# The first half of a base product in the place of ten spare matmuls

## The chip, the cores and the metric

The kernel runs on all 8 cores of one Trainium2 chip. Two cores share one of the four sequences of 512 tokens, and no core waits for another. A run's time is that of the slowest core, in microseconds (us); what is quoted of a kernel is the median of several runs. The engines of a core are TensorE (PE, with its weight loads as PEld), VectorE (DVE), ScalarE (ACT), GpSimd (POOL) and SyncE (SP), which here only issues transfers. They meet at semaphores.

## What is computed

Six blocks, one after the other, each with a layer norm in front and a residual sum behind:

```python
x = x + 0.5 * _L0_ffn_ref(_layernorm(x), ...)       # a_: LoRA experts, top-1 of 8
x = x + _L0_attn_ref(_layernorm(x), ...)            # m_: 32 heads, one key/value head, ALiBi
x = x + 0.5 * _L0_ffn_ref(_layernorm(x), ...)       # b_: as a_
x = x + 0.5 * _L1_ffn_ref(_layernorm(x), ...)       # c_: the block of this change
x = x + _L1_attn_ref(_layernorm(x), ...)            # h_: 32 heads with own keys and values
x = x + 0.5 * _L1_ffn_ref(_layernorm(x), ...)       # d_: as c_

# _L1_ffn_ref
y = jnp.einsum('bth,oh->bto', x, W_base) + b_base               # the base product
z = jnp.einsum('bth,erh->bter', x, A)                           # low rank, 4 experts of rank 8
logits = (jnp.einsum('bth,eh->bte', x, router_W) + router_b)[..., active]
alpha = jax.nn.softmax(jnp.log(prior + EPS) + logits / GAMMA, axis=-1)
return y + jnp.einsum('bteo,bte->bto', contribs, alpha)         # contribs: z by Bm, times SCALING
```

The block c_ works on 512 tokens with 512 features.

## The kernel before

The 512 tokens of a core are four tiles of 128. They go through the blocks between the two attentions in two groups: A is tiles 0 and 1, B is tiles 2 and 3 (`GROUPS`). Each engine runs its own program, and all of them walk through the same written order of steps: `MIDDLE` (L302) lists the steps that each group passes, and the string `MIDDLE_ORDER` (L71) says which group takes its next step. `merged` (L81) turns both into one sequence. PE (L733), ACT (L910 in its part) and DVE (L1233) read it, and an engine that has nothing to do in a step passes over it. So an exchange of two letters in the string moves work on every engine that has a part in the two steps.

For c_ the steps of a group, with what each engine does in them, are:

- `ln`: DVE (`norm`, L933) makes the layer norm of both tiles, nine short operations each, and writes `xhat`.
- `T`: PE (`turn_rows`, L423) waits for `xhat` of the tile and turns it in four transposes of 128x128 into the bank `Y[t]`. ACT (`take_rows`, L762) copies the bank to `act_high`, rounded, and DVE (`low_rows`, L969) writes what the rounding left to `act_low`.
- `z`: PE (`low_rank`, L451) waits for both parts and multiplies by the low-rank and router weights: 12 matmuls a tile (4 chunks, 3 products of high and low parts) with only 36 columns each, into `Z[t]`. DVE (`logits`, L1006) takes the logits, ACT (`exp_logits`, L781) their exponentials.
- `base`: PE (`base`, L459) multiplies by `W_base`, 12 matmuls a tile with 512 columns, into `Y[t]`, whose transposed rows have been read by then. The sum is left open. For tile 0 it first waits for the split of `w_base` on POOL. On DVE this step is `mix` (L1016): softmax weights times z, into `wz`.
- `turn`: PE (`turn_mixed`, L464) transposes `wz`, ACT copies it to `wzT`.
- `experts`: PE (`experts`, L469) adds the expert product to the open sum in `Y[t]`; DVE adds half of it to `x`.

The next layer norm (`q_`) follows, then its transposes and the value and key projections of the second attention.

The order around the change is, before: z of A, T of B, base of A, turn of A, z of B, experts of A, base of B, `q_` norm of A.

`keep_busy` (L416) issues spare matmuls of 128x512 bf16 into the bank `Z[3]`, whose results nobody reads. The table `BUSY` (L74) says ahead of which step and tile and how many. They stand ahead of the wait of the step: six ahead of T of tile 0, eight ahead of z of tile 0, ten ahead of T of tile 2, two ahead of z of tile 2.

Of the kernel before, what the change touches and what calls it, by code (L numbers as in the profile page):

```python
# [63 lines left out]
GROUPS = [(0, 1), (2, 3)]  # L64
# [3 lines left out]
OTHERS = {"s": "select", "p": "pick", "c": "cut", "k": "project", "n": "rest"}  # L68
START_ORDER = "AABABBAAABcABBskB"
START_PE = "AABABBAAABBcABskB"  # L70
MIDDLE_ORDER = "nAABABABBAAABBABABAABABABABBABkB"  # L71
LAST_ORDER = "nAABABABABABBAB"

BUSY = {("b_", "T", 0): 6, ("c_", "T", 0): 6, ("c_", "T", 2): 10, ("c_", "z", 0): 8, ("c_", "z", 2): 2,  # L74
        ("d_", "T", 1): 6, ("d_", "z", 0): 4}

FFN0 = ("ln", "T", "up", "turn", "down")
# [3 lines left out]
def merged(steps, groups, order):  # L81


    at = {g: iter(steps) for g in "AB"}
    for g in order:
        if g in at:
            yield next(at[g]), groups["AB".index(g)]
        else:
            yield (OTHERS[g], ""), ()
# [45 lines left out]
def macaron(nc, w, out):  # L135
# [20 lines left out]
    with ctx:  # L156
# [34 lines left out]
        def shared(first, then):  # L191

            made = []
            sizes = [sum((2 if t == BF16 else 4) * int(np.prod(s[1:])) for _, s, t in each) for each in (first, then)]
            with ExitStack() as c:
                made.append([sb(n, s, t, c) for n, s, t in first])
            with ExitStack() as c:
                made.append([sb(n, s, t, c) for n, s, t in then])
            sb(first[0][0] + "_place", [P, max(sizes) // 4])
            return made  # L200
# [82 lines left out]
        def nth(tag, t):  # L283

            return t + 1 + (QT if tag in ("b_", "d_", "q_") else 0)
# [23 lines left out]
        def tile_of(t):  # L309
            return slice(t * P, (t + 1) * P)  # L310
# [85 lines left out]
        with nc.Block() as block:  # L396
            @block.tensor
            def _(pe):
                def products(dst, factors, start=True, stop=True):

                    for i, (a, b) in enumerate(factors):
                        last = pe.matmul(dst, a, b, start=start and i == 0, stop=stop and i == len(factors) - 1)  # L402
                    return last

                def thrice(a, b, chunks=range(KC)):

                    found = []
                    for k in chunks:
                        (ah, al_), (bh, bl) = a(k), b(k)
                        found += [(ah, bh), (ah, bl), (al_, bh)]  # L410
                    return found

                def act_cols(cols):
                    return lambda k: (act_high[:, k, cols], act_low[:, k, cols])

                def keep_busy(count):  # L416


                    for _ in range(count):
                        pe.matmul(Z[3].rearrange("p (k q) -> p k q", q=P), identb[:],  # L420
                                  identb[:].unsqueeze(1).broadcast_to([P, 512 // P, P]), start=True, stop=True)

                def turn_rows(tag, t):  # L423
                    s = F[tag]
                    keep_busy(BUSY.get((tag, "T", t), 0))
                    pe.wait_ge(s["xhat"], nth(tag, t))
                    for k in range(KC):
                        last = pe.transpose(Y[t][:, k * P:(k + 1) * P], xhat[:, t, k * P:(k + 1) * P], ident[:])  # L428
                    last.then_inc(s["xt_ready"], 1)
# [21 lines left out]
                def low_rank(tag, t):  # L451
                    s = F[tag]
                    keep_busy(BUSY.get((tag, "z", t), 0))
                    pe.wait_ge(s["xt_high"], nth(tag, t))
# [4 lines left out]
                def base(tag, t):  # L459
                    if tag == "c_" and t == 0:  # L460
                        pe.wait_ge(split1, SPLIT_AT["w_base"])
                    products(Y[t][:], thrice(act_cols(tile_of(t)), lambda k: (w_base[0][:, k, :], w_base[1][:, k, :])), stop=False)
# [20 lines left out]
                def output(at, t, chunks):  # L483
                    s, weights = AT[at.tag], w_o1 if at.own_k else w_o0

                    pe.wait_ge(s["norm_done"], chunks[-1] + 1 + (t if chunks[-1] == CHUNKS - 1 else 0))
                    if chunks[0] == 0:
                        if t == QT - 1:
                            pe.wait_ge(s["o_done"], UNITS)
                        if t == 0:  # L490
                            for item in at.items[-TURNS:]:
                                item_read(pe, at, item)
                            if at.own_k:
                                pe.wait_ge(cut_in["w_o1"], 2 * KC * 16)
                            else:
                                pe.wait_ge(high0, 3)
                                pe.wait_ge(low0, 2 + CHUNKS)
                    last = products(Y[t][:], thrice(act_cols(tile_of(t)), lambda k: (weights[0][:, k, :], weights[1][:, k, :]), chunks),
                                    start=chunks[0] == 0, stop=chunks[-1] == CHUNKS - 1)
                    if chunks[-1] == CHUNKS - 1:  # L500
                        last.then_inc(s["out_done"], 1)
# [3 lines left out]
                def step(tag, name, tiles):  # L505
                    for t in tiles:
                        if name == "turn":
                            (turn_gated if tag in ("a_", "b_") else turn_mixed)(tag, t)
                        elif name == "out":
                            output(ATT0 if tag == "m_" else ATT1, t, range(CHUNKS - 1, CHUNKS))  # L510
                        elif name in run:
                            run[name](tag, t)

                def project(at, i, kind, c, tokens=slice(0, SEQ)):

                    s = AT[at.tag]
                    cols = slice(c * P, (c + 1) * P)
                    if not at.own_k:
                        weights = w_kv0 if kind == "K" else w_q0
                        cols = slice(0, KV_COLS) if kind == "K" else cols  # L520
                    else:
                        weights = w_k1 if kind == "K" else w_q1
                    if at.own_k and kind == "Q":
                        moving = lambda k: tuple(a[:, k, :].rearrange("p (t q) -> p t q", q=P)[:, :, 0:OWN] for a in (act_high, act_low))
                        tokens = slice(0, at.queries)
                    else:
                        moving = lambda k: (act_high[:, k, tokens], act_low[:, k, tokens])
                    if at.own_k and i in BANK_BEFORE1:
                        pe.wait_ge(s["rest_done"], BANK_BEFORE1[i] + 1)
                    last = products(head_bank(at, i)[0:cols.stop - cols.start, tokens],  # L530
                                    thrice(lambda k: (weights[0][:, k, cols], weights[1][:, k, cols]), moving))
                    if tokens.stop == (at.queries if kind == "Q" else SEQ):
                        last.then_inc(s["proj"], 1)
# [197 lines left out]

                first_half = slice(0, len(GROUPS[0]) * P)
                for (tag, name), tiles in merged(MIDDLE, GROUPS, MIDDLE_ORDER):  # L733
                    step(tag, name, tiles)
                    if tag == "project":
                        pe.wait_ge(split1, SPLIT_AT["w_k1"])
                        pe.wait_ge(F["q_"]["xt_high"], nth("q_", GROUPS[0][-1]))
                        pe.wait_ge(F["q_"]["xt_low"], nth("q_", GROUPS[0][-1]))
                        for i in EARLY_KEYS:
                            project(ATT1, i, *HEAD1[i], first_half)  # L740
# [20 lines left out]
            def _(act):  # L761
# [27 lines left out]
                def step(tag, name, tiles):  # L789
                    for t in tiles:  # L790
                        if name in run:
                            run[name](tag, t)
# [116 lines left out]
                units(ATT0)  # L909
                for (tag, name), tiles in merged(MIDDLE, GROUPS, MIDDLE_ORDER):  # L910
                    step(tag, name, tiles)
# [14 lines left out]
            def _(dve):  # L926
# [305 lines left out]
                units(ATT0)  # L1232
                for (tag, name), tiles in merged(MIDDLE, GROUPS, MIDDLE_ORDER):  # L1233
                    if tag == "rest":
# [308 lines left out]
```

## Time and profile before

| | us |
|---|---|
| median of 3 runs | 349.84 (348.99 to 350.39) |
| the profiled execution | 353.32 |
| its span, first to last instruction, on core 7, the slowest | 351.2 |
| spans of the 8 cores | 341.1 to 351.2 |
| mean granted TensorE clock of the 8 cores | 0.913 to 0.942 |
| PE busy | 295.4 (84% of the span) |
| DVE, ACT, POOL busy | 217.0, 126.8, 91.7 |

Busy time is the sum of an engine's instructions. The granted clock is 1.00 at the full rate of TensorE and 0.50 at half of it. The chain of waits follows the work that ended last back from the end of the kernel; its 3.3% of "issue" is time in which the engine waited for nothing that the profile shows. The block of this change runs from about 182 to 218 us of the span.

### The profile page before, as it was taken

Reading aid. Unit: us, or ns where it says so; the run is one execution under the profiler, and the core shown is the slowest. Engines: PE = TensorE matmul, PEld = TensorE weight load, DVE = VectorE, ACT = ScalarE, POOL = GpSimd, SP = SyncE. Lnnn points to the kernel's source line nnn. Section 1 sums busy time; section 2 is a strip of 40 time slices with the busy share of each in tenths; the row PEclk is TensorE's granted clock in tenths of the full one; section 3 lists DMA queues with packets and bytes.
Section 4 is the critical chain, followed back from the end, with each engine's and each line's share of the span. In section 5 each row is a group of like instructions: output and inputs, shape, how many; then the busy total and the mean of one; then the engine's idle time right before and its main releaser. Section 6 shows DMA issues by size and latency. Waiting matters only on the chain.

```text
span 351.2 us, 5412 instructions; the slowest of 8 cores (341.1 to 351.2 us)
## 1 busy us (share of the span) xinstructions
PE 295.4 (84%) x1934; PEld 178.5 (51%) x1934; DVE 217.0 (62%) x632; ACT 126.8 (36%) x226; POOL 91.7 (26%) x168
## 2 busy tenths in 40 slices
PE   1959896899798699799689999998849888969596
PEld 1739862343233233257456766887524444536273
DVE  5797858766687548135979245515756685731732
ACT  1251492464455355621121111226563433532010
POOL 1230000975755646564200000007302210000000
PEclk9987988799899989999999869999969998978878
DMA  6850043136264534410520010105312542200001
GB/s 175 248 165 2 2 135 102 61 96 217 78 215 122 184 105 141 148 64 1 208 60 3 0 29 2 30 2 160 121 55 67 151 153 72 86 25 2 0 1 60
DMA packets 22404, 31.16 MB, mean 89 GB/s; under 512 B 6175, under 2 KB 14396, under 8 KB 22115
## 3 DMA queue, kind: packets, MB, share of 16 engines
q1 hardware_dynamic: 18249, 18.23, 17.5%
q0 software_dynamic: 4128, 12.59, 11.1%
q8 instruction: 15, 0.25, 0.3%
q14 instruction: 12, 0.10, 0.1%
HBM read 15.74 MB, written 4.99 MB: 59 GB/s over the span
## 4 chain that ended last, share of the span: by engine, by line
PE 55%; DVE 26%; DMA 7%; ACT 5%; SPq 4%; issue 3%; ACTq 0%; DVEq 0%
PE Y L402 15%; DVE neg_max L1074 11%; PE S L402 9%; DMA Qs<-nm_rows 5%; PE Y L602 5%; PE Y L549 4%; PE S L586 4%; PE S L420 3%; PE S L578 3%; SPq L388 2%; PE Y L551 2%; PE Y L472 2%; PE Y L428 2%; DMA x<-in_x 2%; DVE ln_stats L952 2%
## 5 line engine op out<-in xcount | busy, mean ns | idle before, releaser
L1074 DVE TENSOR_REDUCE neg_max<-Y 128x1 f32<-128x512 f32 (+3 forms) x136 | 81.1, 653 | 39.5 <-PE Y L551 39.2
L856 ACT ACTIVATE probs<-S 128x1024 f32<-128x1024 f32 (+1 forms) x80 | 62.0, 805 | 31.4 <-PE S L580 14.2
L388 POOL DMA_DIRECT2D Ks<-k_parts x32 | 16.3, 516 | 96.0 <-DVE k_parts L1063 74.3
L602 PE MATMUL Y<-probs,vv 128*32 128x128 f32 (+5 forms) x512 | 39.9, 387 | 1.6 <-ACT probs L856 1.2
L586 PE MATMUL S<-Qs,k_all 105*128 105x512 bf16 x80 | 30.1, 411 | 5.1 <-DMA Qs<-nm_rows 4.2
L549 PE MATMUL Y<-k_all,Qs 102*128 102x128 bf16 (+3 forms) x128 | 30.7, 322 | 1.6 <-DVE neg_max L1074 1.2
L428 PE MATMUL Y<-ident,xhat 128*128 128x128 f32 x88 | 13.0, 292 | 15.9 <-DVE xhat L966 15.9
L549 PE MATMUL Y<-Ks,Qs 102*128 102x256 bf16 (+1 forms) x64 | 19.0, 346 | 7.1 <-DVE neg_max L1074 5.7
L586 PEld LDWEIGHTS S<-Qs,k_all 105*128 105x128 bf16 x80 | 8.2, 102 | 28.7 <-ACT probs L856 11.5
L551 PE MATMUL Y<-causal,identb 128*128 128x128 bf16 (+2 forms) x88 | 22.7, 258 | 0.0
L578 PE MATMUL S<-Qs,Ks 105*128 105x256 bf16 (+3 forms) x128 | 17.3, 262 | 4.4 <-DMA Qs<-nm_rows 4.4
L549 PEld LDWEIGHTS Y<-k_all,Qs 102*128 102x128 bf16 x128 | 12.1, 104 | 17.4 <-DVE neg_max L1074 6.3
L428 PEld LDWEIGHTS Y<-ident,xhat 128*128 128x128 f32 x88 | 10.6, 151 | 19.8 <-DVE xhat L966 11.3
L602 PEld LDWEIGHTS Y<-probs,vv 128*32 128x32 f32 x512 | 10.2, 109 | 18.2 <-ACT probs L856 9.7
L975 DVE TENSOR_TENSOR act_low<-Y,act_high 128x512 fp32r<-128x512 f32 x14 | 9.1, 686 | 15.9 <-ACT act_high L765 15.9
L848 ACT CAST nm_rows<-Y 48x128 bf16<-48x128 f32 (+1 forms) x16 | 4.1, 257 | 38.3 <-PE Y L561 38.3
L870 ACT COPY o_raw<-Y 128x512 f32<-128x512 f32 (+1 forms) x16 | 7.7, 479 | 27.6 <-PE Y L602 27.6
L551 PE MATMUL Y<-causal_own,identb 128*128 128x256 bf16 (+1 forms) x48 | 15.4, 321 | 0.0
L765 ACT CAST act_high<-Y 128x512 fp32r<-128x512 f32 x14 | 7.6, 591 | 21.4 <-PE Y L428 21.3
L952 DVE BATCH_NORM_STATS2 ln_stats<-x 128x6 f32<-128x512 f32 x20 | 12.9, 682 | 3.0 <-DMA x<-in_x 3.0
L578 PEld LDWEIGHTS S<-Qs,Ks 105*128 105x128 bf16 x128 | 9.1, 107 | 10.6 <-DMA Qs<-nm_rows 4.9
L420 PE MATMUL S<-identb 128*128 128x512 bf16 x42 | 14.0, 486 | 0.0
(237 smaller groups left out, 656.9 us busy)
## 6 DMA issues: line engine op xcount, KB each, us to landing
Qs<-q_parts SPq DMA_DIRECT2D x32, 96.0 KB, 2.1
Ks<-k_parts POOLq DMA_DIRECT2D x32, 96.0 KB, 2.2
Qs<-q_parts SPq DMA_DIRECT2D x32, 48.0 KB, 1.9
x<-in_x SPq DMA_DIRECT2D x4, 256.0 KB, 4.6
w_q<-in_wq SPq DMA_DIRECT2D x1, 1024.0 KB, 12.1
w_o<-in_wo SPq DMA_DIRECT2D x1, 1024.0 KB, 8.0
staged<-in_w_q POOLq DMA_DIRECT2D x2, 512.0 KB, 4.3
staged<-in_w_v POOLq DMA_DIRECT2D x2, 512.0 KB, 5.1
```

The lines of the kernel that those rows point to most:

```text
L388: eng.dma_start(stack[0:SLOPE0, n % STACKS, j, :], slots[(n % 2) * UH + j::CH]).then_inc(out_sem, 16)
L402: last = pe.matmul(dst, a, b, start=start and i == 0, stop=stop and i == len(factors) - 1)
L420: pe.matmul(Z[3].rearrange("p (k q) -> p k q", q=P), identb[:], identb[:].unsqueeze(1).broadcast_to([P, 512 // P, P]), start=True, stop=True)
L428: last = pe.transpose(Y[t][:, k * P:(k + 1) * P], xhat[:, t, k * P:(k + 1) * P], ident[:])
L549: pe.matmul(view[:, i, :], queries(at, n)[0:MAX0, j, tile_of(qt)], keys(at, n, j, MAX0, slice(0, wide)), start=i == 0, stop=False)
L551: pe.matmul(view[:, :, wide - masked:wide], identb[:], mask[:].unsqueeze(1).broadcast_to([P, len(heads), masked]), start=False, stop=True) ...
L578: pe.matmul(bank[:, b, :], keys(at, n, j, USED, tile_of(kt)), queries(at, n)[:, j, kt * at.width:at.queries], start=b == 0, stop=False)
L586: last = pe.matmul(bank, keys(at, n, 0, USED, tile_of(kt)), queries(at, n)[:, :, tile_of(qt)], start=True, stop=qt != kt)
L602: last = pe.matmul(pO[32 * j:32 * (j + 1), kt * at.width:at.queries], v, probs_for(at, kt, j), start=kt == 0, stop=kt == QT - 1)
L856: act.activation(probs_of(at, kt, members), scores_view(at, i), ACT.Exp, scale=SCORE_SCALE).then_inc(s["exp_done"], 1)
L952: return dve.bn_stats(stats[:, t, :], x_of(tag)[:, t, :])
L1074: dve.tensor_reduce(neg_max[:, qt, heads[0]:heads[0] + m], turning[at.at[item] % 3][:, 0:m * wide].rearrange("p (h k) -> p h k", h=m), AX. ...
```

## The change

In the shared order the step "base of A" moves ahead of "T of B". PE reads the two in a way of its own: base product of tile 0, transposes of tiles 2 and 3, base product of tile 1. The step T of B is then passed over on PE, as it is done already. Two entries of `BUSY` go: the ten spare matmuls ahead of T of tile 2 and the two ahead of z of tile 2. On DVE `mix` of A now stands ahead of `low_rows` of B. ACT has no part in the step base, so its order stays as it was.

```diff
-MIDDLE_ORDER = "nAABABABBAAABBABABAABABABABBABkB"
+MIDDLE_ORDER = "nAABABABBAAABBABAABABABABABBABkB"
 LAST_ORDER = "nAABABABABABBAB"
 
-BUSY = {("b_", "T", 0): 6, ("c_", "T", 0): 6, ("c_", "T", 2): 10, ("c_", "z", 0): 8, ("c_", "z", 2): 2,
+BUSY = {("b_", "T", 0): 6, ("c_", "T", 0): 6, ("c_", "z", 0): 8,
         ("d_", "T", 1): 6, ("d_", "z", 0): 4}
...
                 for (tag, name), tiles in merged(MIDDLE, GROUPS, MIDDLE_ORDER):
-                    step(tag, name, tiles)
+                    if (tag, name) == ("c_", "base") and tiles == GROUPS[0]:
+                        base(tag, tiles[0])
+                        for t in GROUPS[1]:
+                            turn_rows(tag, t)
+                        base(tag, tiles[1])
+                    elif (tag, name, tiles) != ("c_", "T", GROUPS[1]):
+                        step(tag, name, tiles)
```

## Rows read from the trace of the kernel before

**Rows 1.** Spans and mean granted clock of the cores.

```profile
core 2: 341.1 us, clock 0.942
...
core 7: 351.2 us, clock 0.914
```

**Rows 2.** Chain of waits, core 7, 180 to 240 us: start us, us, what (x count).

```profile
188.74 2.59 PE S L402 x24
191.32 3.87 PE S L420 x10
195.19 0.87 PE Y L428 x8
196.07 5.57 PE Y L402 x24
201.64 0.22 PE S L467 x2
201.86 0.43 PE S L420 x2
202.29 2.58 PE S L402 x24
204.88 3.27 PE Y L472 x4
208.15 7.61 PE Y L402 x24
...
215.98 0.87 PE Y L428 x8
```

**Rows 3.** Stretches of core 7: us, busy time (x instructions) by engine, PEclk, DMA share, GB/s.

```profile
191.20:195.20 4.00, 4.00 (x14) 1.60 (x14) 1.62 (x10) 0.67 (x4) 0.00 (x0) 0.57 0.01 2
195.20:201.00 5.80, 5.80 (x30) 4.85 (x29) 1.98 (x8) 1.08 (x2) 0.00 (x0) 1.00 0.00 0
...
205.00:208.00 3.00, 3.00 (x4) 0.76 (x3) 0.96 (x4) 0.67 (x4) 0.00 (x0) 0.55 0.00 0
```

**Rows 4.** Chain of waits, core 2, 176 to 236 us.

```profile
187.41 2.18 PE S L420 x10
...
199.28 1.91 PE Y L472 x4
201.19 5.77 PE Y L402 x24
```

**Rows 5.** Chain of waits, core 1, 176 to 236 us.

```profile
187.69 2.18 PE S L420 x10
...
202.43 7.97 PE Y L402 x24
```

**Rows 6.** Order of time on PE, core 7: start us, us, instruction.

```profile
209.10 0.63 PE L402 MATMUL Y<-w_base_high,act_low 128*128 128x512 f32 x1
209.53 0.63 PE L402 MATMUL Y<-w_base_high,act_high 128*128 128x512 f32 x1
```

**Rows 7.** Order of time on DVE, core 7.

```profile
191.50 1.00 DVE L966 TENSOR_SCALAR xhat<-x,ln_mean_var,ln_y 128x512 f32<-128x512 f32 x2
...
196.29 1.29 DVE L975 TENSOR_TENSOR act_low<-Y,act_high 128x512 fp32r<-128x512 f32 x2 [3.46 <-ACT act_high L765]
...
197.95 0.32 DVE L1028 TENSOR_TENSOR wz<-S,al 128x32 f32<-128x32 f32 x2
...
208.19 0.69 DVE L1004 SCALAR_TENSOR_TENSOR x<-Y,x 128x512 f32<-128x512 f32 x1 [1.01 <-PE Y L472]
...
212.37 1.00 DVE L966 TENSOR_SCALAR xhat<-x,ln_mean_var,ln_y 128x512 f32<-128x512 f32 x2
```

**Rows 8.** Order of time on ACT, core 7.

```profile
193.28 0.18 ACT L784 ACTIVATION_READ_ACCUMULATOR ex<-lg,nm 128x1 f32 x1
195.67 1.08 ACT L765 CAST act_high<-Y 128x512 fp32r<-128x512 f32 x2 [2.21 <-PE Y L428]
```

**Rows 9.** Order of time on POOL, core 7.

```profile
160.39 2.80 POOL L1273 TENSOR_TENSOR w_base_low<-staged,w_base_high 128x256 fp32r<-128x256 f32 x4
```


## The prediction

> **What bounds the kernel now.** I read four views. First the spans of the cores [rows 1]: they differ by 10.1 us (341.1 to 351.2) although all cores run the same program, and the fastest has the highest mean clock. So a part of the time depends on what clock TensorE is granted, and this part is not the same on every core. Second the chain of waits through the block c_ [rows 2]: from 188.74 to beyond 215.98 each piece is PE, and each begins where the last one ends. Nothing that PE does there waits for another engine, so in this stretch the work of PE is the time, and the spare matmuls (S L420) stand in the chain with 3.87 us for ten and 0.43 us for two. Third the stretches with the granted clock [rows 3]: PE is busy for all of 191.2 to 195.2 and of 205 to 208, yet the clock is 0.57 and 0.55 there, that is mostly the lower of the two levels (1.2 GHz for 2.4), and 1.00 from 195.2 to 201. Fourth the same chain on two other cores [rows 4, 5], which tells what the pieces cost where the clock stays up.
>
> What PE did before each fall is z: 24 matmuls of 36 columns in 2.59 us. After z of A the clock fell on core 7, not on cores 1 and 2. After z of B it fell on cores 7 and 1 and not on core 2 (experts of A 3.27 us on core 7, 1.91 on core 2; base of B 7.61 and 7.97 for 5.77) [rows 2, 4, 5].
>
> **What goes: twelve spare matmuls.** At the full clock the ten cost 2.18 us on cores 1 and 2 [rows 4, 5] and the two cost 0.43 on core 7 [rows 2]: 2.61 us, all in the chain. On core 7 the ten took 3.87, as most of them ran at the low clock. The difference, 3.87 - 2.18 = 1.69, is the price of the low stretch and not of the spare matmuls: whatever runs in those same microseconds pays it, and after the change this is the base product of tile 0. So I take 2.61 on core 7 too. The upper bound is that the low stretch goes with them: 3.87 + 0.43 = 4.30. The lower bound of this term by itself is 2.61; what the clock may take back comes below.
>
> **What moves: the base product of tile 0.** Half of the 24 matmuls in 5.57 us [rows 2] is 12 x 0.232 = 2.79 us. It is paid once before and once after, so moving it costs nothing while the clock is the same. At the low clock the matmuls of this kind start 0.43 us apart (209.10 and 209.53) [rows 6], so a half would take 12 x 0.43 = 5.2 us; that is what the new place costs at worst, 2.4 us more.
>
> *Its own waits.* z of A has waited for both parts of tiles 0 and 1, so the rows of these tiles are there and their banks are read. The split of w_base on POOL ends at 163.2 [rows 9], 28 us before 191.32. Without that cover POOL would be the bound; it is far away.
>
> *Transposes of tiles 2 and 3.* They wait for xhat, which DVE has at 192.0 and 192.5 [rows 7]. PE comes to them at 191.32 + 2.79 = 194.11. The base product covers the wait with 1.6 us to spare; with nothing in this place PE would have stood for up to about 0.7 us.
>
> *z of B* waits for both parts of tile 2, then 3. By the old distances: transposes end at 194.11 + 0.87 = 194.98; ACT began act_high 0.39 before the old end of the transposes (195.67 against 196.06) and DVE ended act_low 1.52 after it (196.29 + 1.29 = 197.58) [rows 2, 7, 8]. So act_low is complete at 196.50. PE goes on with the base product of tile 1 to 197.77 and the transposes of wz to 197.99. Slack 1.5 us, where it was 201.86 - 197.58 = 4.3.
>
> *mix of A ahead of low_rows of B on DVE.* The new wait is for the exponentials, which end at 193.46 [rows 8]. Queued behind it on DVE is low_rows of B, for which z of B waits. mix took 0.69 us (from the end of act_low at 197.58 to 198.27, the end of wz) [rows 7], so it is over at about 194.2, about 1.0 us before act_high of tile 2 can be there (194.59 + 0.6). It delays nothing, and wz stands 3.5 us before its transposes at 197.77. If the exponentials came 1 us late, low_rows would begin to be pushed, and only after 1.5 us more would PE feel it.
>
> *The next stage.* The norm for q_ begins with the second sum of x, right behind the experts of A (208.19 against 208.15), and has the first xhat 4.7 us later and the second at 213.37 [rows 7]. PE comes to its transposes after base of B and two small transposes: 5.77 + 0.22 = 6.0 us at the full clock [rows 2, 4]. This slack of 1.3 us isn't touched, since mix of B, the norm and base of B keep their order. Everything behind it hangs on values made here, none on a time that stays put, so what is won goes on to the end. The transfers of x into x_own start earlier by the same amount and meet nothing new.
>
> **The clock.** What the trace can't show is whether the lower level comes more or less often. Two things change ahead of z of B. Before it stood 5.57 us of 512-column matmuls and two spare ones; now 2.79 us of them, behind 0.87 us of transposes. Behind z of A a base product stands instead of spare matmuls; both have 512 columns, and the ten last 2.18 us, the product 2.79. The first speaks for a lower clock at z of B, the second slightly for a higher one at z of A. One fall like that at 191 costs 1.69 us, and one more on each core that ends last would leave 2.61 - 1.69 = 0.9. One less would make it 4.3. I take zero, as z of B already brings the clock down on cores 1 and 7.
>
> PE was busy for 4.00 of 4.00 us where the clock was 0.57 [rows 3], so unbroken work didn't hold it. The Trainium skill (TensorE: Matmul & The Clock Gate, "Why this matters for your kernels") asks for no pauses of more than about 3 us between matmuls. By that rule alone the twelve spare ones were worth nothing where PE never pauses, and the result is the full 2.61; by the row, narrow work can bring the clock down in spite of them, and 0.9 to 4.3 is open. The row decides.
>
> **The sum.** Spare matmuls -2.61, base product 0, waits 0, clock 0: -2.6 us. The profiled execution took 353.32 us for a span of 351.2, so 2.1 us lie around it. It would be 350.7 with a span of 348.6. Against the median of 349.84, which is 3.5 lower than the profiled one, it is 347.2 us.
>
> **The rivals.**
>
> *The clock takes it back* (0.17). One low stretch more on the cores that end last: 349.84 - 0.9 = 348.9. For it speaks the halved run of wide matmuls ahead of z of B; against it, that core 7 had its fall at z of B even behind the whole run.
>
> *The low stretch goes too* (0.12): 4.3 us less, 345.5. For it speaks that only some cores have one behind z of A and that the product lasts 0.6 us longer than what it replaces.
>
> *A new wait* (0.06). act_low of tile 3 or the exponentials are later than the distances say and z of B stands for 1 to 2 us: about 348.5. Against it are slacks of 1.5 and 1.0 us that come from the same trace.
>
> *Slower* (0.07): the half product between two pieces of narrow work doesn't hold the clock, and PE runs at the low level from the base product of tile 0 through that of tile 1. Each of the 24 matmuls then costs 0.43 for 0.232, +0.198, in all +4.75 us, less 2.61: +2.1 us, 352.0. It decides from the 14th such matmul on (2.61 / 0.198 = 13.2). Against it: the clock was back at 1.00 for the base product that followed these same transposes [rows 3]. The Trainium skill (the same page, "PE-mode transpose") says that transposes don't count as busy for the clock. By that rule 0.87 us between the two products would be as good as empty; the row at 195.2 begins among the transposes and is at the full clock, which shows their rate and leaves open how they count.
>
> **How the numbers follow.** Forecast 0.58 (347.2), smaller gain by the clock 0.17 (348.9), by a wait 0.06 (348.5), larger gain 0.12 (345.5), slower 0.07 (352.0). About 0.5%, or 1.75 us, is what a measurement can tell from no change, so "faster" means under 348.1. It holds the forecast and the larger gain: 0.70. Within: 0.23. Slower: 0.07. The range from 345.3 to 349.2 takes in the larger gain and the one that the clock has taken back, and leaves out the slower case and the edges.
>
> **What would show it.** In the chain of the changed kernel S L420 has no x10 and no x2 in the block c_; between z of A and the transposes stands a base product x12 of about 2.8 us, or up to 5.2 if the clock is low there. PE sits idle nowhere from z of A to the `q_` transposes. z of B starts about 6.7 us after the end of z of A at the full clock (2.79 + 0.87 + 2.79 + 0.22) instead of 9.3 (2.18 + 0.87 + 5.57 + 0.22 + 0.43). I am wrong if PE waits for act_low or xhat in this stretch, or if the granted clock stays at 0.5 across both half products, or if the stretch is shorter and the time isn't.

## The result, and the profile after

The changed kernel takes 346.68 us (345.93 to 347.62, 4 runs) against 350.12 before (348.99 to 350.71, 4 runs): a ratio of 0.9898, 95% interval 0.9858 to 0.9938. In microseconds that is 3.4 less, between 2.2 and 5.0. A second measurement of the same kernel, among the experiments, has 0.9932 (0.9881 to 0.9982), 2.4 less. The forecast was 2.6 less and 347.2. Some executions of every kernel are clearly slower, most of them with a lower clock on the cores of one die; all ratios and means over runs here leave them out.

The profiled execution took 347.62 us, with a span of 345.5 on its slowest core, now core 6. Chain of waits of the changed kernel, core 6 (start, us, what), the answer to [rows 2]:

```profile
184.37 2.59 PE S L402 x24
186.95 4.43 PE Y L402 x12
191.38 0.87 PE Y L428 x8
192.25 2.78 PE Y L402 x12
195.03 0.22 PE S L467 x2
195.25 2.59 PE S L402 x24
197.84 3.60 PE Y L472 x4
201.44 7.31 PE Y L402 x24
208.75 0.22 PE S L467 x2
208.97 0.87 PE Y L428 x8
```

The pieces x10 and x2 of S L420 are gone. Where the ten stood is a base product of 12 matmuls, then the transposes, then the other 12. From z of A to the q_ transposes (208.97) every piece is PE and begins where the last one ends: no new wait. But the half product took 4.43 us here, experts of A 3.60 and base of B 7.31. Stretches of the same core (us, busy time and instructions of PE, PEld, DVE, ACT, POOL, then the granted clock), beside [rows 3]:

```profile
186.95:191.38 4.43, 4.43 (x15) 3.45 (x15) 2.33 (x15) 0.67 (x4) 0.00 (x0) 0.61 0.01 2
191.38:195.25 3.87, 3.87 (x25) 3.25 (x23) 1.29 (x2) 1.15 (x3) 0.00 (x0) 1.00 0.00 0
...
197.84:201.44 3.60, 3.60 (x5) 1.06 (x5) 1.05 (x4) 0.67 (x4) 0.00 (x0) 0.51 0.00 0
201.44:208.75 7.31, 7.31 (x26) 5.78 (x27) 5.19 (x27) 0.00 (x0) 0.00 (x0) 0.77 0.16 36
```

PE is busy for all of each, and the clock is 0.61 in the half product, 1.00 in the transposes and the second half, 0.51 in the experts. Core 3 of the changed kernel kept the clock behind z of A, and its half product has about the length of the forecast (2.87 us for 2.79). Its base of B ran in part at the low clock (7.33 us, where core 2 of the kernel before had 5.77 [rows 4]):

```profile
189.26 2.87 PE Y L402 x12
...
200.51 7.33 PE Y L402 x24
```

VectorE on core 6 (start, us, instruction), beside [rows 7]:

```profile
187.13 1.00 DVE L972 TENSOR_SCALAR xhat<-x,ln_mean_var,ln_y 128x512 f32<-128x512 f32 x2
...
189.46 0.32 DVE L1034 TENSOR_TENSOR wz<-S,al 128x32 f32<-128x32 f32 x2
192.47 1.29 DVE L981 TENSOR_TENSOR act_low<-Y,act_high 128x512 fp32r<-128x512 f32 x2 [2.69 <-ACT act_high L771]
```

xhat of both tiles is complete at 188.13, 3.3 us before the transposes at 191.38; wz is written at 189.78, before act_low; and act_low is complete at 193.76, while z of B begins at 195.25. The slack of z of B is 1.5 us, as forecast.

**Over all cores.** The profile of one core mixes the change with the luck of its clock. The stretch from the start of z of A to the start of the value projection of `q_` holds all that was changed. For each kernel its length on each of the 8 cores was taken from the order of time on PE, with the time at the low clock (granted clock 0.5) and the idle time of PE in it. "Rest" is length less idle less half the time at the low clock: what the stretch would take at the full clock without waits.

| kernel | length, mean (min to max) | at the low clock | idle | rest |
|---|---|---|---|---|
| before | 28.43 (25.42 to 30.31) | 6.4 | 0 | 25.2 |
| changed | 25.65 (24.44 to 27.66) | 6.0 | 0 | 22.7 |
| changed, second measurement | 25.45 (24.43 to 27.64) | 5.5 | 0 | 22.7 |
| spare_back | 29.66 (28.67 to 30.27) | 9.0 | 0 | 25.2 |
| old_order_bare | 27.11 (25.39 to 29.72) | 7.3 | 0.77 | 22.7 |
| whole_base | 28.30 (27.05 to 30.30) | 9.4 | 0.84 | 22.8 |
| spread_z | 24.45 (22.89 to 27.58) | 3.4 | 0 | 22.7 |
| spread_both | 23.14 (22.75 to 24.31) | 0.9 | 0 | 22.7 |
| all_three | 22.75 (22.75 to 22.76) | 0 | 0 | 22.7 |

The column "rest" has two values, with and without the twelve spare matmuls: 2.5 us apart. What is left of the differences is idle time and the clock, and the clock's part is as large as the change itself.

A mean of eight cores from one execution is itself uncertain. The last block (d_) is the same code in the first eight rows of this table, and there the mean time at the low clock from its first to its last matmul of z went from 1.5 to 4.7 us. So a difference of 1 us in the column "at the low clock" says nothing, one of 3 us something, and the gap between 6 and 0 is clear.

### The profile page after: what moved, and what is told of

Its sections match the earlier page's. It is cut to its first block, busy times and chain, and to the rows that moved or that the text cites. A ratio compares the mean times of both kernels' runs of the same rounds, so it can differ in the third digit from the quotient of the medians.

```text
span 345.5 us, 5388 instructions; the slowest of 8 cores (338.1 to 345.5 us)
## 1 busy us (share of the span) xinstructions
PE 292.0 (85%) x1922; PEld 178.0 (52%) x1922; DVE 216.2 (63%) x632; ACT 126.8 (37%) x226; POOL 91.3 (26%) x168
## 4 chain that ended last, share of the span: by engine, by line
PE 52%; DVE 29%; DMA 6%; ACT 5%; issue 4%; SPq 2%; ACTq 0%; DVEq 0%
PE Y L402 17%; DVE neg_max L1080 12%; PE S L402 6%; PE Y L602 5%; DMA Qs<-nm_rows 4%; PE Y L549 4%; PE S L586 3%; PE S L578 2%; PE Y L428 2%; PE Y L472 2%; DVE ln_stats L958 2%; PE Y L551 2%; PE S L420 2%; SPq L388 2%; DVE xhat L972 1%
## 5 line engine op out<-in xcount | busy, mean ns | idle before, releaser
L586 PE MATMUL S<-Qs,k_all 105*128 105x512 bf16 x80 | 29.1, 397 | 3.6 <-DMA Qs<-nm_rows 2.6
L428 PE MATMUL Y<-ident,xhat 128*128 128x128 f32 x88 | 13.8, 303 | 15.5 <-DVE xhat L972 15.5
L771 ACT COPY xT<-Y 128x512 f32<-128x512 f32 x8 | 4.5, 587 | 25.9 <-PE Y L428 25.7
```

The costliest lines, as they stand in the source:

```text
L586: last = pe.matmul(bank, keys(at, n, 0, USED, tile_of(kt)), queries(at, n)[:, :, tile_of(qt)], start=True, stop=qt != kt)
L771: act.copy((xT if tag in ("a_", "b_") else act_high)[:, :, tile_of(t)], Y[t][:].rearrange("p (k q) -> p k q", k=KC)).then_inc(s["xt_high"], 1)
```

## The experiments

Theory: the gain is the time of the twelve spare matmuls, the product in their place costs nothing, and the clock nets zero. Rival: the order of work also moves the clock, and this decides a good part of the time.

**The new order with the spare matmuls back.**

```diff
-BUSY = {("b_", "T", 0): 6, ("c_", "T", 0): 6, ("c_", "z", 0): 8,
+BUSY = {("b_", "T", 0): 6, ("c_", "T", 0): 6, ("c_", "T", 2): 10, ("c_", "z", 0): 8, ("c_", "z", 2): 2,
```

> The changed kernel with the ten spare matmuls put back, now between the base product of tile 0 and the transposes of tiles 2 and 3, and the two ahead of z of tile 2 put back as well: the new order alone. Theory (the gain is the time of the twelve spare matmuls, 2.18 + 0.43 us, and the order by itself brings nothing): as slow as before, 350.1 us, within 0.3%. Rival (the new order brings something by itself, through the clock or a shorter wait): 349 us or less, 0.3% or more under before.

Measured: ratio to before 0.9963 (0.9914 to 1.0011), so no difference that can be told. Chain of waits, core 0:

```profile
183.00 2.58 PE S L402 x24
185.58 4.43 PE Y L402 x12
190.02 2.17 PE S L420 x10
192.19 0.87 PE Y L428 x8
```

The half product stands ahead of the ten, which take 2.17 us, and nothing waits for anything. The order alone brings nothing by its work: its rest is the 25.2 of before. In this profile its stretch is 1.2 us longer, with 9.0 us at the low clock for 6.4, and half of that difference (1.3) accounts for it. Over all runs no such difference is seen (49.8 us at the low clock in the whole span for 49.4, in the table below). The ratio by itself leaves both open, as 0.9963 lies 0.4% under before, where the rival began at 0.3%; the unchanged rest, and a mean span only 0.3 us shorter, speak for the theory.

**The old order without them.**

```diff
-BUSY = {("b_", "T", 0): 6, ("c_", "T", 0): 6, ("c_", "T", 2): 10, ("c_", "z", 0): 8, ("c_", "z", 2): 2,
+BUSY = {("b_", "T", 0): 6, ("c_", "T", 0): 6, ("c_", "z", 0): 8,
```

> The kernel before with the twelve spare matmuls taken out and nothing in their place, the old order. Theory: 2.61 us less work on TensorE, but it waits about 0.7 us for xhat of tile 2 behind z of A, and z of B still has its rows in time: 1.9 us less than before, 348.2 us, and the base product of tile 0 as cover is worth the other 0.7. Rival (spare matmuls hold the clock, and idle time behind z brings it down on more cores): 350 us or more.

Measured: 0.9974 (0.9937 to 1.0010), 0.9 us less than before, where 1.9 was expected. Chain of waits, core 0:

```profile
190.97 0.47 DVE xhat L966
...
191.48 1.55 PE Y L428 x8
193.04 6.71 PE Y L402 x24
199.75 0.22 PE S L467 x2
```

and what its PE waited for from 188 to 194 us (waiter, releaser, total, times, longest):

```profile
PE Y L428 <- DVE xhat L966: 0.8, 1, 0.8
```

The wait for xhat of tile 2 is there, 0.77 us on every core for 0.7 expected. Behind it the clock is low on every core: the transposes take 1.55 for 0.87 and base of A 6.71 for 5.58. On the stretch the kernel gains 1.3 us of the 2.8 of the changed one. So moving the product into the hole is worth 0.77 us for the wait; another 0.6 to 0.9 is the clock (half of 7.3 less 6.0 or 5.5), a difference within the uncertainty of such means. The rival's time (350 or more) didn't come. Its mechanism is there in part: right behind the wait the clock fell on all eight cores, where it fell there on two of eight before.

**The whole product ahead of the transposes.**

```diff
-                    if (tag, name) == ("c_", "base") and tiles == GROUPS[0]:
-                        base(tag, tiles[0])
-                        for t in GROUPS[1]:
-                            turn_rows(tag, t)
-                        base(tag, tiles[1])
-                    elif (tag, name, tiles) != ("c_", "T", GROUPS[1]):
-                        step(tag, name, tiles)
+                    step(tag, name, tiles)
```

> The changed kernel with the base products of tiles 0 and 1 both ahead of the transposes of tiles 2 and 3. Theory: z of B then comes to its rows too early. By the distances of before, act_low of tile 2 is complete 7.3 us behind the end of z of A, and TensorE gets there at 5.57 + 0.87 + 0.22 = 6.7: a wait of about 0.6 us, and 0.6 us more than the changed kernel, 347.3. Rival (the base product in one piece holds the clock better ahead of z of B): not slower than the changed kernel, 346.7 or less.

Measured: 0.9964 (0.9927 to 1.0000), hardly faster than before and 1.1 to 2.3 us slower than the changed kernel. Chain of waits, core 1:

```profile
186.42 7.22 PE Y L402 x24
193.63 0.45 PE Y L428 x4
...
194.11 0.59 ACT act_high L765
...
194.73 0.70 DVE act_low L975
...
195.57 2.82 PE S L402 x24
...
200.31 7.29 PE Y L402 x24
```

The chain leaves PE behind the first transposes and goes through act_high and act_low to z of B: the wait that was foretold, 0.84 us for 0.6. It explains a third of the loss of 2.7 us on the stretch. The rest is the clock, 9.4 us low for 6.0. So the mechanism was right and the size too small, and the rival (a product in one piece holds the clock) is wrong as far as the time goes: this kernel had more time at the low clock, not less. That the single piece is the reason isn't shown. Of the 9.4 us, 7.7 come after z of B has begun, and ahead of it stand transposes and the wait of 0.84 us; the clock may have fallen for the wait.

**The narrow work of the second group broken up.** PE's sequence behind the transposes of wz was z2, z3, experts of A, base 2, base 3; it becomes z2, experts of A, base 2, z3, base 3.

```diff
-MIDDLE_ORDER = "nAABABABBAAABBABAABABABABABBABkB"
+MIDDLE_ORDER = "nAABABABBAAABBABAABAAABBBABBABkB"
...
+                    elif (tag, name) == ("c_", "z") and tiles == GROUPS[1]:
+                        low_rank(tag, tiles[0])
+                        step(tag, "experts", GROUPS[0])
+                        base(tag, tiles[0])
+                        low_rank(tag, tiles[1])
+                        base(tag, tiles[1])
```

> The changed kernel with the narrow work of the second group broken up: z of tile 2, experts of A, base of tile 2, z of tile 3, base of tile 3, where z of tiles 2 and 3, experts of A and base of B followed each other; VectorE makes the next layer norm of A ahead of the logits of B. TensorE's work is the same. Theory of the sum alone: no difference from the changed kernel, 346.7 us within 0.3%. Theory of the clock (the low stretches around z of B, 1 to 3 us lost on six of eight cores of before and five of eight after, come from the 4.5 us of z and experts in one run): they go on most cores, experts of A 1.91 us and base at 0.23 us a matmul, and the time falls by 1 to 2 us more, to 345.2 or so. A third outcome, a wait for wz of B or for xhat of the next norm, would show as idle time ahead of the transposes, and then the time is 346.7 or more.

Measured: 0.9853 (0.9801 to 0.9904). Against the changed kernel's 0.9932 and 0.9898 that is 1.6 to 2.8 us less from the same instructions. Chain of waits, core 0:

```profile
193.86 1.25 PE S L402 x12
195.11 1.91 PE Y L472 x4
197.02 3.00 PE Y L402 x12
200.01 1.24 PE S L402 x12
201.26 2.87 PE Y L402 x12
204.13 0.22 PE S L467 x2
```

Experts take 1.91 us and both halves of base of B have the full clock (3.00 and 2.87 for 12). Six of eight cores look like this, where on six of eight cores of the changed kernel, and on seven of eight before, the experts or base of B ran partly at the low clock. PE isn't idle. Work and waits in the stretch are unchanged, so what it won there is the clock. The ratios of the two kernels have overlapping intervals; what settles the matter is spread_both and all_three below.

**The changed kernel again**, beside the next ones on the same chip.

> The changed kernel itself, so that its time stands beside the others of this call. Theory of the sum: 2.6 us under before, a ratio of 0.9925. The first measurement had 0.9898 (3.4 us).

Measured: 0.9932 (0.9881 to 0.9982). Both measurements hold the 2.6 us of the sum, which is a ratio of 0.9926. Two of its cores have the low clock in the half product, where five had in the first profile: the same kernel gets another pattern in each execution, and only means over cores, best over several executions, say anything of it.

**The last block in the same way.**

```diff
-        ("d_", "T", 1): 6, ("d_", "z", 0): 4}
+        ("d_", "z", 0): 4}
...
+                    if (name, tiles) == ("T", OWN_GROUPS[1]):
+                        base(tag, 0, range(0, KC // 2))
+                        turn_rows(tag, 1)
+                        base(tag, 0, range(KC // 2, KC))
+                    elif (name, tiles) != ("base", OWN_GROUPS[0]):
+                        step(tag, name, tiles)
```

The third argument of `base` is new here: the chunks to multiply, two of four in each half.

> The changed kernel with the same idea carried to the last block (d_): the six spare matmuls ahead of the transposes of tile 1 go, the first half of tile 0's base product (6 matmuls) stands in their place and the second half behind the transposes, where it covers the wait for act_low. Theory (what counts is the time of the spare matmuls): 6 x 0.216 = 1.3 us less than the changed kernel, 345.4 us if that has 346.7; no idle time ahead of the transposes, as xhat of tile 1 is there when z of tile 0 ends. Rival (half a product doesn't hold the clock between narrow work): the low stretch lies over more of this block and the time is that of the changed kernel or more.

Measured: 0.9913 (0.9863 to 0.9963) beside 0.9932 for the changed kernel: the right sign, and not to be told from nothing by the times. The rows tell more, below.

**Both groups broken up.** z0, base 0, z1, transposes, base 1 in place of z0, z1, base 0, transposes, base 1; the rest as in spread_z.

```diff
-BUSY = {("b_", "T", 0): 6, ("c_", "T", 0): 6, ("c_", "z", 0): 8,
+BUSY = {("b_", "T", 0): 6, ("c_", "T", 0): 6, ("c_", "z", 0): 5,
...
+                    if (tag, name) == ("c_", "z") and tiles == GROUPS[0]:
+                        low_rank(tag, tiles[0])
+                        base(tag, tiles[0])
+                        low_rank(tag, tiles[1])
...
-                        base(tag, tiles[0])
                         for t in GROUPS[1]:
                             turn_rows(tag, t)
                         base(tag, tiles[1])
```

> spread_z with the same done for the first group: z of tile 0, base of tile 0, z of tile 1, transposes of tiles 2 and 3, base of tile 1; the base product now covers the wait of z of tile 1, so five spare matmuls stand ahead of z of tile 0 in place of eight. Theory of the clock: the low stretches that five of eight cores of the changed kernel show behind z of A (base of tile 0 in 4.43 for 2.87 us) go as well; with 0.65 us for three spare matmuls this is 1 to 1.7 us less than spread_z, about 4 us under the changed kernel's 346.7 in all: 343.5. Rival (spreading the second group has brought what there was, and mix of A comes later now, as z of tile 1 does): z of tile 2 waits for its rows, and the time is that of spread_z, 345 or more.

Measured: 0.9871 (0.9814 to 0.9928), beside 0.9932 for the changed kernel on the same chip, 2.1 us less where 3.2 was expected. Beside spread_z (0.9853, measured on another chip) no further gain can be told by the time, which is what the rival had said; but the wait that the rival named isn't there (idle 0), and the stretch is 1.3 us shorter than in spread_z. Chain of waits, core 2:

```profile
185.54 1.48 PE S L402 x12
187.03 2.88 PE Y L402 x12
189.91 1.25 PE S L402 x12
...
195.09 1.25 PE S L402 x12
196.34 1.91 PE Y L472 x4
198.25 2.98 PE Y L402 x12
201.24 1.25 PE S L402 x12
202.48 2.88 PE Y L402 x12
```

Not one piece is at the low clock. Six of eight cores have 22.75 us for the stretch, the other two 24.3. The z of tile 0 comes slightly ahead of its rows: behind the five spare matmuls PE waits 0.15 us for act_low, and z counts as 1.48 us for 1.25.

**All of it.**

> spread_both and last_split in one kernel. Theory: both gains add, as the blocks lie 130 us apart and everything between hangs on values alone: spread_both less 1.3 us, about 342 us. Rival (a shorter way through c_ meets a transfer or another queue later on): no faster than spread_both.

Measured: 0.9869 (0.9787 to 0.9951), 1.3% under before and the same as spread_both. All eight cores have 22.75 to 22.76 us for the stretch. In the last block, core 3 of this kernel, and under it core 4 of the changed one, both at the full clock there:

```profile
322.16 1.48 PE S L402 x12
323.65 1.49 PE Y L402 x6
325.14 0.46 PE Y L428 x4
325.59 1.40 PE Y L402 x6
...
327.09 1.48 PE S L402 x12
```

```profile
322.45 1.48 PE S L402 x12
323.94 1.32 PE S L420 x6
325.26 0.63 PE Y L428 x4
325.88 2.80 PE Y L402 x12
328.68 1.25 PE S L402 x12
```

From the end of the first z to the end of the second it is 4.93 us (323.64 to 328.57) for 6.00 (323.93 to 329.93): 1.07 less for the 1.3 expected, as z of tile 1 comes to its rows a little early: PE is idle for 0.10 us ahead of it, and it takes 1.48 for 1.25. The same block over all eight cores, from the first to the last matmul of z and priced as in the table above, has a rest of 7.0 to 7.1 us in every kernel with the old order and of 6.0 in all_three, with 0.10 us idle: 0.9 to 1.0 less. The times can't show 1.07 us: the interval of this kernel is 5.8 us wide. Whether all_three beats spread_both in time stays open; that both beat the changed kernel is shown by the stretch and by the mean span over cores, less surely by the ratios.

**Whole spans, over all runs.** The mean span over the cores is steadier than the time of the slowest core, and the span and mean clock of each core are known for every run, not only for the profiled one. The time at the low clock of a core is then 2 x (1 - mean clock) x span, and "rest" is the span less half of it. Waits are still in this rest.

| kernel | runs | mean span | at the low clock | rest |
|---|---|---|---|---|
| before, beside the next four | 24 | 345.8 | 49.4 | 321.1 |
| spare_back | 7 | 345.5 | 49.8 | 320.6 |
| old_order_bare | 10 | 344.5 | 50.6 | 319.2 |
| whole_base | 12 | 345.5 | 51.4 | 319.8 |
| spread_z | 6 | 341.0 | 43.8 | 319.1 |
| before, beside the next four | 10 | 345.3 | 48.3 | 321.2 |
| changed, second measurement | 12 | 341.9 | 47.2 | 318.3 |
| last_split | 8 | 340.9 | 45.0 | 318.4 |
| spread_both | 5 | 339.9 | 42.6 | 318.6 |
| all_three | 5 | 339.2 | 43.0 | 317.7 |
| changed, first measurement | 4 | 341.9 | 47.5 | 318.1 |

The standard error is 0.1 to 0.3 us for the rest and 0.4 to 1.5 for the time at the low clock. old_order_bare lost 1.9 us of rest, just what was expected of it, and the clock took 0.6 back. The three kernels with the narrow work broken up have 3.4 to 4.6 us less at the low clock than the changed one, worth 1.7 to 2.3 us. Two things stay open: spread_z has 0.8 us more rest than the changed kernel, though its stretch has none more, and last_split shows none of its 1 us in the rest of the whole span, while all_three has 0.9 less than spread_both.

## Why the prediction was right, and where not

- *PE is the bound of the stretch*: right. Rest falls by what is taken out of PE.
- *Spare matmuls, -2.61*: the rest fell from 25.2 to 22.7, 2.5. Right in size.
- *The low stretch is no property of the spare matmuls*: right. On core 7 of before they took 3.87 us; on core 6 of the changed kernel the product in their place took 4.43 for 2.87. What runs there pays.
- *The product as cover for xhat, 0.7*: right, 0.77 in old_order_bare.
- *Slack of z of B, 1.5 us*: right to 0.1 on core 6; whole_base, which used it up, waited 0.84 for 0.6.
- *mix ahead of low_rows*: nothing waits; wz was written 2.7 us before act_low began.
- *The next stage keeps its slack*: right, no idle time on PE ahead of the `q_` transposes on any core.
- *The clock, 0 us*: near as a net over 8 cores (6.4 us low before, 6.0 and 5.5 after, worth 0.2 to 0.4; in the whole span 48.3 and 47.2, worth 0.5), and wrong as a picture. I treated it as chance around a fixed mean. spread_both and all_three show that the order sets the mean: with the same products the stretch has 0.9 and 0 us at the low clock. The step that failed is where the forecast named the halved run of wide matmuls ahead of z of B as what speaks for a lower clock there, and the wide product behind z of A as what speaks for a higher one. From z of B on, the mean time at the low clock was 5.5 us before and 3.8 and 4.7 in the two profiles of the changed kernel; up to z of B it was 0.9 before and 2.1 and 0.9 after. old_order_bare, which has the whole run right ahead of the small transposes and z of B, has 3.4 from z of B on: halving the run did no harm that can be told. These differences are no larger than what the same code shows from one execution to the next, so that the term came out near zero is in part luck. The forecast saw that the clock falls behind z and didn't ask what breaking that work up would bring; spread_z found 1.6 to 2.8 us in the same lines by the ratios, 1.4 by the mean spans.
- *Where the rest of the 3.4 comes from*: 2.5 of work and 0.2 to 0.4 of clock make 2.7 to 3.0 on the stretch. Over the whole span of the second measurement it is 2.9 of rest and 0.5 of clock, which is the 3.4 by which the mean span fell. The 0.4 us of rest outside the stretch is about the standard error of this difference, and no experiment was aimed at it. It stays open.

The advice of the Trainium skill (TensorE: Matmul & The Clock Gate, "Why this matters for your kernels") to leave no long pauses between matmuls gave, taken alone, the right sum here, 2.6. The measurements show that it can't be the whole account of the clock: PE had no pause in this stretch in any kernel with 0 idle, and the time at the low clock went from 9.0 us to 0.

## What to carry to other kernels

Spare matmuls that fill a wait can be replaced by real ones of the same width if a product's inputs are ready there; split it where the next wait needs cover, and check the slack of what comes later. Then look at the granted clock on all cores, not only on the slowest one: here it fell behind runs of narrow matmuls though the engine was never idle, and alternating narrow and wide pieces of the same work took 2.0 us off the mean span, where the change itself took 3.4. Reduce luck by taking the mean over cores of the stretch, with time at the low clock priced at half, and see first how much that mean differs where the code is the same.

## What had not been expected

- The order of the same matmuls moved the time at the low clock in a stretch of 23 us from 9.4 us (whole_base) to 0 on all eight cores (all_three), up to 4.7 us of time. Ahead of the stretch all_three also has three spare matmuls fewer, and whole_base has 0.84 us of waiting in it; with the same matmuls and no waiting in either, it is 6.0 (changed) to 0.
- More dense work didn't hold the clock here: spare_back has all the spare matmuls and the new order, and 9.0 us low in its profile for 6.0 and 5.5 in the changed kernel without them. That they make it worse isn't shown: over all runs it has 49.8 us in the whole span for 49.4 before.
- A wide product in one piece behind z doesn't keep the clock up: base of A took 7.22 us on four of eight cores of whole_base, for 5.6 at the full clock. What all kernels with little time at the low clock share is that z and experts don't stand together in one run. Whether it is the few columns of z, the few rows of the experts (33 of 128) or only the length of the run that counts, no run here separates.
